# A graph network and a mixture of experts on one core: edge positions from f16 matmuls, table scatters without rings, and ScalarE and VectorE trading parts of the expert tiles

## The chip, the cores and the metric

The kernel runs on one core of one Trainium2 chip. The metric is the device time of one execution in microseconds (us). The core has five engines that run their own instruction streams and wait for each other by semaphores: TensorE (PE, matmuls into the PSUM banks), VectorE (DVE), ScalarE (ACT), GpSimd (POOL, which also issues the indirect DMAs, by an index for each of 128 partitions) and SyncE (SP, which issues plain DMAs).

## What is computed

A graph of 6250 nodes with 256 channels and 100,000 edges, sorted by `dst`, goes through three message-passing layers; then every node goes through the two best of six experts.

```python
edge_index = jnp.stack([src, dst])        # inside: dst = edge_index[0], src = edge_index[1]
def gnn(x):
    h = x @ W_in + b_in
    deg = jnp.maximum(segment_sum(ones_like(dst), dst, n), 1.0)[:, None]
    for l in range(3):
        agg = segment_sum(h[src], dst, n) / deg
        h = relu(agg @ W_agg[l] + h @ W_self[l] + b_hid[l])
    return h @ W_out + b_out
def ffn(f):                               # 6 experts of 256 -> 256 -> 256 -> 256, top 2
    ...
    return jnp.sum(sel * routing_weights[..., None], axis=2)
x = x + gnn(layernorm(x))
x = x + ffn(layernorm(x))
```

The names cross over: the kernel's target of an edge (`tgt`) is the `src` argument, and the edges are not sorted by it. So the kernel sorts them itself.

## The kernel before

**Sorting.** The 6250 nodes are 49 tiles of 128. The edges lie as 128 partitions of 784 columns. Each edge gets a slot, so that all edges of one target tile lie in one run of slots, and every run fills whole groups of 128; there are 833 such groups. First VectorE makes for each of the 49 tiles a 0/1 mask of the edges that belong to it and counts them by partition (L1121). A few tiny matmuls turn the counts into the base of each run in each partition. Then comes the layer norm of the input (L1147 to L1159). Then a loop over the 49 tiles gives each edge its slot: VectorE makes the mask again (L1173), runs a prefix sum along the 784 columns that starts at the base (L1191), GpSimd multiplies it by the mask (L523), and VectorE adds the product to the positions (L1178). While this loop runs, PE and ScalarE do the input layer: for each of seven bodies of seven tiles the normalised rows (L675), their transposes (L873), `W_in` (L907) and the first `W_agg` (L885).

**The slot table.** A table in slot order holds each edge's source node and its place in the tile. Two ways fill it at the same time. For the first 448 of the 784 columns, VectorE builds one-hots of the slot (L1229 and L1231, three instructions for a column) in a ring of 8, and PE adds their products into four banks (L925). The other 336 columns are written by indirect DMAs into a table in DRAM, one DMA of 128 words for a column (L535); ScalarE copies slots and records into two half rings of six columns ahead of them (L711, L712). SyncE then reads the DRAM table back, and VectorE adds it to the banks and decodes it (L1240 to L1255).

**The layers.** For each layer GpSimd gathers 128 source rows at a time (L554, 833 times), PE adds them by one-hot matmuls (L951), and VectorE adds the banks to the node rows (L1285). The finishing parts follow.

**The experts.** The rows of each expert are packed into 104 tiles of 128. For a tile GpSimd gathers 128 feature rows (L592), PE transposes them (L1054), multiplies by three weights (L1066, L1077), and GpSimd scatters the result (L617). The tiles are software-pipelined: in slot n PE transposes tile n, does the first product of n-1, the second of n-2 and the third of n-3. ScalarE takes the transposes (L811) and both hidden layers (L818) out of the banks; VectorE copies the tile's weights into a working buffer (`words_in`, L1489, 1796 words a partition, four buffers) and adds the last bias (`rows_in`, L1496). Eight tiles are one turn of the loop; at its start VectorE loads the eight expert numbers into registers, and GpSimd waits for the gathers and scatters of the turn, copies the next eight index columns (L601, L610) and goes on. `rows_in` waits until the scatters that read its output buffer have landed (`y_free`).

## Time and profile before

| | |
|---|---|
| time, median of 3 runs | 4770.13 us (4769.8 to 4778.36) |
| time of the profiled execution | 4762.45 us |
| its span in the trace | 4760.7 us |
| PE busy | 2991.3 us, 63% |
| DVE busy | 2499.6 us, 53% |
| ACT busy | 557.6 us, 12% |
| POOL busy | 3203.1 us, 67% |
| mean granted TensorE clock | 0.768 |

The time lies 1.75 us above the span. Three stages follow each other: the sorting and the slot table (up to about 814 us), the three layers (to about 4134 us for the gathers), and output layer, router and experts. Busy shares over the whole span mix these stages, so the rows below are taken from one stage each. A number after `x` is how many instructions a row merges; the bracket gives the idle time of the engine before the instruction and what ended it.

### The profile page before, as it was taken

Reading aid. Unit: us, or ns where it says so; the run is one execution under the profiler, and the core shown is the slowest. Engines: PE = TensorE matmul, PEld = TensorE weight load, DVE = VectorE, ACT = ScalarE, POOL = GpSimd, SP = SyncE. Lnnn points to the kernel's source line nnn. Section 1 sums busy time; section 2 is a strip of 40 time slices with the busy share of each in tenths; the row PEclk is TensorE's granted clock in tenths of the full one; section 3 lists DMA queues with packets and bytes.
Section 4 is the critical chain, followed back from the end, with each engine's and each line's share of the span. In section 5 each row is a group of like instructions: output and inputs, shape, how many; then the busy total and the mean of one; then the engine's idle time right before and its main releaser. Section 6 shows DMA issues by size and latency. Waiting matters only on the chain.

```text
span 4760.7 us, 59721 instructions
## 1 busy us (share of the span) xinstructions
PE 2991.3 (63%) x11724; PEld 2001.4 (42%) x11724; DVE 2499.6 (53%) x5331; ACT 557.6 (12%) x1623; POOL 3203.1 (67%) x3169
## 2 busy tenths in 40 slices
PE   3649951555666566666665666756656566577984
PEld 2513320333443434544343444533334343356883
DVE  9999951444444444444444444444444444466445
ACT  2500000000000001100000000200000000032542
POOL 1568876777777775577777777377777777405773
PEclk9879985777777677767777777777777777797997
DMA  2100000333333335333333333433333333621226
GB/s 95 41 0 0 0 0 16 105 104 104 105 104 104 105 104 86 106 104 104 104 105 104 104 104 101 91 105 105 105 105 105 105 105 105 128 93 34 77 78 203
DMA packets 211766, 422.77 MB, mean 89 GB/s; under 512 B 60352, under 2 KB 124608, under 8 KB 211744
## 3 DMA queue, kind: packets, MB, share of 16 engines
q0 software_dynamic: 140688, 355.18, 27.3%
q1 hardware_dynamic: 64672, 60.93, 3.9%
q10 hardware_dynamic: 6384, 6.42, 0.4%
q8 instruction: 7, 0.11, 0.0%
q14 instruction: 15, 0.12, 0.0%
HBM read 375.99 MB, written 46.34 MB: 89 GB/s over the span
## 4 chain that ended last, share of the span: by engine, by line
issue 27%; POOL 24%; PE 21%; DMA 16%; DVE 5%; DVEq 5%; POOLq 1%; SPq 1%; ACT 0%; ACTq 0%
POOL gath L554 15%; PE bank L951 13%; DMA gath<-g_rows,idx_ring 11%; POOL records L535 6%; DVEq L1268 4%; PE bank L1066 2%; POOL selfp L523 2%; PE bank L885 2%; DVE onehot L1275 2%; DMA records<-selfp 2%; PE bank L1077 1%; DVE acc L1285 1%; PE bank L958 1%; DMA hT_all<-expert_rows 1%; DMA gath<-features,onehot 1%
## 5 line engine op out<-in xcount | busy, mean ns | idle before, releaser
L554 POOL DMA_INDIRECT gath<-g_rows,idx_ring x2499 | 2378.9, 952 | 766.5 <-issue 577.3
L951 PE MATMUL bank<-gath,onehot 128*128 128x257 f32 x4998 | 1846.2, 509 | 1397.3 <-DVE onehot L1275 808.9
L951 PEld LDWEIGHTS bank<-gath,onehot 128*128 128x128 f32 x4998 | 1139.4, 249 | 2079.0 <-issue 1342.2
L1285 DVE TENSOR_TENSOR acc<-acc,bank 128x257 f32 x2499 | 1056.5, 423 | 1259.5 <-PE bank L951 1110.6
L1275 DVE TENSOR_TENSOR onehot<-bank,tables 128x1152 f32<-128x1152 f32 (+1 forms) x294 | 365.8, 1285 | 521.5 <-issue 521.5
L535 POOL DMA_INDIRECT records<-selfp x336 | 395.7, 1178 | 110.9 <-issue 91.4
L925 PE MATMUL bank<-selfp 128*128 128x512 f16 (+1 forms) x1792 | 355.5, 344 | 106.9 <-DVE selfp L1231 106.9
L742 ACT COPY selfp<-bank 128x256 f32 x147 | 54.7, 372 | 1939.2 <-PE bank L958 1939.2
L925 PEld LDWEIGHTS bank<-selfp 128*128 128x128 f16 x1792 | 141.0, 98 | 321.5 <-DVE selfp L1231 245.0
L1229 DVE TENSOR_SCALAR selfp<-gath,misc,tables 128x128 f16<-128x128 f16 x896 | 261.5, 361 | 0.0
L523 POOL TENSOR_TENSOR selfp<-selfp 128x784 f32<-128x784 f32 x49 | 113.5, 2317 | 178.3 <-DVE selfp L1191 178.3
L1231 DVE TENSOR_SCALAR selfp<-gath,misc 128x834 f16<-128x834 f16 x448 | 218.4, 487 | 0.0
L1066 PE MATMUL bank<-acc 128*128 128x128 f32 x1664 | 209.6, 280 | 5.6 <-DVE acc L1489 2.9
L1066 PEld LDWEIGHTS bank<-acc 128*128 128x128 f32 x1664 | 199.8, 196 | 6.9 <-ACT acc L811 3.3
L885 PE MATMUL bank<-wg,onehot 128*128 128x256 f32 (+1 forms) x784 | 180.0, 385 | 28.0 <-DVE selfp L1334 19.4
L885 PEld LDWEIGHTS bank<-wg,onehot 128*128 128x128 f32 x784 | 147.0, 192 | 53.4 <-issue 34.5
L958 PE MATMUL bank<-ws,misc 128*128 (+1 forms) x588 | 156.2, 389 | 0.0
L738 ACT COPY idx_ring<-tables 128x8 int32 x147 | 29.2, 199 | 1050.8 <-PE bank L951 1050.8
L592 POOL DMA_INDIRECT gath<-features,onehot x104 | 125.2, 1203 | 40.3 <-issue 19.8
L617 POOL DMA_INDIRECT expert_rows<-gath,onehot x104 | 122.4, 1177 | 33.3 <-issue 29.3
L1489 DVE COPY acc<-hT_all 128x1796 f32 x104 | 116.5, 1123 | 47.2 <-issue 28.8
L818 ACT ACTIVATE acc<-bank,acc 128x128 f32<-128x128 f32 x416 | 130.0, 363 | 96.3 <-PE bank L1066 96.0
(198 smaller groups left out, 1783.5 us busy)
## 6 DMA issues: line engine op xcount, KB each, us to landing
gath<-g_rows,idx_ring POOLq DMA_INDIRECT x2499, 2.7
g_rows<-gath SPq DMA_DIRECT2D x21, 896.0 KB, 4.1
hT_all<-expert_rows SPq DMA_DIRECT2D x14, 896.0 KB, 11.6
acc<-in_x SPq DMA_DIRECT2D x7, 896.0 KB, 11.1
misc<-in_x SPq DMA_DIRECT2D x7, 896.0 KB, 5.1
features<-gath SPq DMA_DIRECT2D x7, 896.0 KB, 4.1
out_rows<-selfp ACTq DMA_DIRECT2D x7, 896.0 KB, 9.2
records<-selfp POOLq DMA_INDIRECT x336, 2.5
```

The lines of the kernel that those rows point to most:

```text
L523: pool.tensor_tensor(cum, cum, masks[mask_of(b)], ALU.mult).then_inc(msk_ready, 1)
L535: pool.indirect_dma_start(rec_dram, bass.IndirectOffsetOnAxis(ap=slot_ring[:, b:b + 1], axis=0), rec_ring[:, b:b + 1], None).then_inc(scat ...
L554: pool.indirect_dma_start(gath3[:, b, 0:C], None, g_dram, bass.IndirectOffsetOnAxis(ap=idx_ring[:, b:b + 1], axis=0))\
L885: ins = pe.matmul(banks[G_BANK[q]][:, (t - a) * C:(t - a + 1) * C], hr4[:, t, k], wg[:, bass.ds(w * (KC * C) + k * C, C)], start=(k == 0), ...
L925: ins = pe.matmul(banks[2 * part + k][:, 0:z - a], p_lo[:, b, part], p_hi[:, b, a:z], start=False, stop=False, skip_group_check=True)
L951: pe.matmul(banks[bank_of(b)][:, 0:AW], onehot3[:, b], gath3[:, b], start=True, stop=True).then_inc(summed, 1)
L958: ins = pe.matmul(banks[5][:, 0:C], hs3[:, k], ws[:, bass.ds(l * (KC * C) + k * C, C)], start=(k == 0), stop=(k == KC - 1))
L1066: ins = pe.matmul(banks[2 + 2 * w + b % 2][:, m * P:(m + 1) * P], wbuf[b % WBUFS][:, at:at + P], src[b % 2][:, k * P:(k + 1) * P], start=( ...
L1229: nc.vector.tensor_scalar(p_lo[:, b, part], iota_h[:, 0:P], pos_lo[:, at], value[:, at], ALU.is_equal, ALU.mult)
L1231: nc.vector.tensor_scalar(p_hi[:, b], iota_h, pos_hi[:, at], None, ALU.is_equal).then_inc(p_ready, 1)
L1275: nc.vector.tensor_tensor(onehot3[:, a:z], iota_p.unsqueeze(1).to_broadcast([P, z - a, P]), slot_tgt[:, bass.ds(i * RING + a, z - a)].unsq ...
L1285: nc.vector.tensor_tensor(acc[:, row], acc[:, row], banks[bank_of(b)][:, 0:AW], ALU.add)\
```

## The change

- **Counts by PE.** The 49 masks are made without a sum (L1131 of the changed kernel), and PE multiplies them with a one-column selector in f16, so that row t of a bank holds the count of tile t for each of the 784 columns. ScalarE copies the counts out, and one prefix sum over the 784 columns for all tiles at once, with the run bases added, gives an offset for each tile and column. It is split into two f16 parts (below 1024, and the rest).
- **Positions by PE.** For each tile, PE multiplies a lower-triangular f16 matrix with the mask (the running count down the partitions) and adds the tile's offsets by a second matmul, in two halves of 392 columns. VectorE copies the sum out of the bank where the mask is set (`copy_predicated`, L1179). Scan, GpSimd product and sum of before are gone.
- **Order.** The layer norm of the input stands behind the positions and the scatter tables in VectorE's program, and so the input layer starts behind them.
- **Scatters.** 472 columns go through PE and 312 through DMAs. The 312 are written out one after another and read their slots and records from the tables themselves; ScalarE's ring copies are gone.
- **Experts.** `words_in` and the register loads move to ScalarE, `features_out` and both `hidden_out` to VectorE (ReLU as add and max).

```diff
+PE_COLS = 472
+MASKS = 10
+TWO = 64
+SEL = TWO + NT
+HCOLS = COLS // 2
+WSETS = 3
...
@@ gpsimd
-            with pool.Fori(0, BODIES) as i:
-                for b in range(BODY):
-                    pool.wait_ge(cum_ready, i * BODY + b + 1)
-                    cum = cums[cum_of(b)]
-                    pool.tensor_tensor(cum, cum, masks[mask_of(b)], ALU.mult).then_inc(msk_ready, 1)
...
-            with pool.Fori(0, SORT_STEPS) as i:
-                for b in range(SC_RING):
-                    h = b // SC_HALF
-                    if b % SC_HALF == 0:
...
-                        go(pool, sc_filled, i * 2 + (h + 1))
+            pool.wait_ge(sc_tables, 1)
+            for c in range(SC_COLS):
+                pool.indirect_dma_start(
+                    rec_dram, bass.IndirectOffsetOnAxis(ap=sc_slot[:, c:c + 1], axis=0),
+                    sc_rec[:, c:c + 1], None).then_inc(scattered[c % 2], 16)
@@ tensor
+            for t in range(NT):
+                pe.wait_ge(count_mask, t + 1)
+                for h in range(2):
+                    pe.matmul(banks[h][0:SEL, 0:HCOLS], one_column[:, NT - 1 - t:NT - 1 - t + SEL],
+                              masks[t % MASKS][:, h * HCOLS:(h + 1) * HCOLS],
+                              start=(t == 0), stop=(t == NT - 1)).then_inc(counted, 1)
...
+            for t in range(NT):
+                pe.wait_ge(mask_ready, t + 1)
+                if t >= WSETS:
+                    pe.wait_ge(pos_kept, 2 * (t - WSETS + 1))
+                for h in range(2):
+                    pe.matmul(banks[2 + 2 * (t % WSETS) + h][:, 0:HCOLS], lower_h,
+                              masks[t % MASKS][:, h * HCOLS:(h + 1) * HCOLS],
+                              start=True, stop=False)
+                for h in range(2):
+                    ins = pe.matmul(banks[2 + 2 * (t % WSETS) + h][:, 0:HCOLS],
+                                    select_h[0:SEL, t * P:(t + 1) * P],
+                                    offset_h[0:SEL, h * HCOLS:(h + 1) * HCOLS],
+                                    start=False, stop=True)
+                ins.then_inc(slots_summed, 1)
@@ vector
+            for t in range(NT):
+                dve.wait_ge(slots_summed, t + 1)
+                for h in range(2):
+                    if t > 0:
+                        dve.wait_ge(pos_kept, 2 * t - 1 + h)
+                    half = slice(h * HCOLS, (h + 1) * HCOLS)
+                    nc.vector.copy_predicated(pos_sum[:, half], mask_bits[t % MASKS][:, half],
+                                              banks[2 + 2 * (t % WSETS) + h][:, 0:HCOLS])                        .then_inc(pos_kept, 1)
+                    if h == 0 and t + 4 < NT:
+                        make_mask(t + 4, mask_ready)
...
-            def words_in(n, b, expert):
-
-                after(dve, y_done, n - 3)
-                after(dve, y_ready, n - 3)
-                nc.vector.tensor_copy(wbuf[b % WBUFS], experts[:, bass.ds(expert * WEXP, WEXP)])\
-                    .then_inc(words_ready, 1)
+            def features_out(n, b):
+                after(dve, fx_done, n + 1)
+                after(dve, h1_done, n - 1)
+                nc.vector.tensor_copy(fT[b % 2], banks[b % 2][:, 0:C]).then_inc(fx_ready, 1)
```

VectorE's program at the end of the positions, `selfp` being the scratch space in which masks and positions lie. Before, the last step of a turn of the loop:

```order
L1173 ISA
L1173 TENSOR_SCALAR selfp<-selfp,iota_f 128x784
L1191 REGISTER_ALU
L1191 SCALAR_TENSOR_TENSOR selfp<-selfp,base 128x784
L1178 TENSOR_TENSOR selfp<-selfp 128x784
L1182 REGISTER_ALU
L1182 COMPARE_AND_BRANCH
L1178 TENSOR_TENSOR selfp<-selfp 128x784
```

In the changed kernel, the last steps (from the 46th tile on there are no masks left to make):

```order
L1179 COPY_PREDICATED selfp<-selfp,bank 128x392 x2
L1131 TENSOR_SCALAR selfp<-selfp 128x784
L1179 COPY_PREDICATED selfp<-selfp,bank 128x392 x2
L1131 TENSOR_SCALAR selfp<-selfp 128x784
L1179 COPY_PREDICATED selfp<-selfp,bank 128x392 x9
L1185 TENSOR_SCALAR selfp<-selfp 128x784
```

A step of three 784-column instructions, with a GpSimd product between two of them, has become one mask and two predicated copies of 392 columns.

The second place is VectorE's program around the row statistics of the input (`BN_STATS`), which the input layer waits for. Before:

```order
L1142 COPY base<-bank 128x49
L1143 COPY run_end<-bank 49x1
L1147 BN_STATS misc<-acc 128x6 x49
L1153 BN_AGGR mv<-misc 128x2 x49
L1158 RECIPROCAL rstd<-rstd 128x49
L1159 SCALAR_TENSOR_TENSOR nmr<-mv,rstd 128x49
L1168 MEMSET selfp 128x784
```

In the changed kernel:

```order
L1219 TENSOR_TENSOR selfp<-selfp 128x312
L1220 ISA selfp<-selfp 128x624
L1193 BN_STATS misc<-acc 128x6 x49
L1199 BN_AGGR mv<-misc 128x2 x49
L1204 RECIPROCAL rstd<-rstd 128x49
L1205 SCALAR_TENSOR_TENSOR nmr<-mv,rstd 128x49
L1226 UNCONDITIONAL_BRANCH
L1226 ISA
L1232 ISA
L1232 TENSOR_SCALAR selfp<-gath,selfp,tables 128x128
```

The statistics stood ahead of the positions; now they stand behind the last scatter table (L1220) and right ahead of the one-hot loop (L1226, L1232).

The third place is one slot of an expert tile on VectorE, where `hT_all` holds the experts' weights and `bank` is PE's output. Before:

```order
L1489 ISA
L1489 COPY acc<-hT_all 128x1796
L377 REGISTER_ALU
L1496 TENSOR_TENSOR gath<-bank,acc 128x256
L1489 ISA
L1489 COPY acc<-hT_all 128x1796
```

In the changed kernel:

```order
L1509 TENSOR_TENSOR gath<-bank,acc 128x256
L378 REGISTER_ALU
L1491 COPY acc<-bank 128x256
L1499 TENSOR_SCALAR acc<-bank,acc 128x128 x4
L1509 TENSOR_TENSOR gath<-bank,acc 128x256
```

The copy of 1796 words has left VectorE; five instructions that read banks stand in its place.

## Rows read from the trace of the kernel before

**Rows 1.** Timeline, first 80 us: start us, duration us, engine, line, operation.

```profile
6.45 0.97 DVE L1121 TENSOR_SCALAR_CACHE_REDUCE selfp<-selfp 128x784 f16<-128x784 f16 x1
...
50.05 0.56 DVE L1124 TENSOR_SCALAR selfp<-selfp 128x784 int32<-128x784 int32 x1
...
56.92 16.11 DVE L1147 BATCH_NORM_STATS2 misc<-acc 128x6 f32<-128x256 f32 x49
...
78.94 3.55 ACT L675 ACTIVATE gath<-acc,nmr,rstd 128x256 f32<-128x256 f32 x7 [0.84 <-DVE nmr L1159]
```

**Rows 2.** Timeline, the loop over the positions and what follows it.

```profile
80.77 0.76 DVE L1173 TENSOR_SCALAR selfp<-selfp,iota_f 128x784 f16<-128x784 f16 x2 [0.16 <-DVE selfp L1169]
...
291.58 1.84 DVE L1191 TENSOR_TENSOR_SCAN selfp<-selfp,base 128x784 f32<-128x784 f16 x1
...
296.92 0.57 DVE L1205 TENSOR_SCALAR selfp<-selfp 128x784 int32<-128x784 f32 x1
...
303.21 0.51 DVE L1221 CUSTOM_DVE_ANT_0 selfp<-selfp 128x672 uint16<-128x672 uint16 x1
```

**Rows 3.** Timeline of the scatters, beside the one-hot loop and behind it.

```profile
500.14 1.28 POOL L535 DMA_INDIRECT records<-selfp  x1 [0.30 <-issue]
501.73 1.28 POOL L535 DMA_INDIRECT records<-selfp  x1 [0.30 <-issue]
...
800.56 0.97 POOL L535 DMA_INDIRECT records<-selfp  x1 [0.30 <-issue]
801.83 0.97 POOL L535 DMA_INDIRECT records<-selfp  x1 [0.30 <-issue]
```

**Rows 4.** Timeline, where the table is read back and the first layer begins.

```profile
807.15 1.03 DVE L1245 TENSOR_TENSOR selfp<-selfp 128x833 f32<-128x833 f32 x1 [141.75 <-DMA selfp<-records]
...
814.09 0.13 POOL L543 MEMSET gath<- 128x17 f32 x1 [11.30 <-DVEq L1258]
```

**Rows 5.** Timeline of the one-hot loop: its first instruction, PE's wait, its end, the decoding.

```profile
303.69 0.54 DVE L1229 TENSOR_SCALAR selfp<-gath,misc,tables 128x128 f16<-128x128 f16 x2
...
656.03 0.47 PEld L925 LDWEIGHTS bank<-selfp 128*128 128x128 f16 x4 [0.32 <-DVE selfp L1231]
...
658.93 0.64 DVE L1235 TENSOR_SCALAR selfp<-gath,run_end 49x833 f32<-49x833 f16 x1
...
662.93 0.69 DVE L1240 TENSOR_SCALAR selfp<-bank 128x512 f32<-128x512 f32 x1 [3.36 <-PE bank L892]
```

**Rows 6.** Timeline of PE, the end of the input layer.

```profile
194.63 3.08 PE L892 MATMUL bank<-zeros,ident 128*128 128x512 f32 x8 [0.46 <-ACT gath L661]
```

**Rows 7.** Windows: stretch us, its length, busy us of each engine, PEclk, DMA.

```profile
202.00:204.00 2.00, 0.00 (x0) 0.00 (x0) 2.00 (x2) 2.00 (x1) 2.00 (x1) 0.78 0.00 0
...
308.00:310.00 2.00, 2.00 (x11) 1.01 (x9) 2.00 (x8) 0.00 (x0) 1.53 (x2) 0.77 0.01 0
```

**Rows 8.** Groups by line: count, busy us, mean ns, idle before it and releaser.

```profile
L667 ACT COPY hT_all<-onehot 128x1792 f32 x6 | 10.1, 1687 | 1.2 <-ACT onehot L689 1.2
L1489 DVE COPY acc<-hT_all 128x1796 f32 x104 | 116.5, 1123 | 47.2 <-issue 28.8 <-DVE gath L1496 18.5
```

**Rows 9.** The chain that ended last: PE, one tile's slot and the next.

```profile
4486.83 1.79 PE bank L1066 x16
...
4489.70 1.79 PE bank L1066 x16
```

**Rows 10.** Timeline of GpSimd at the turns of the expert loop, and a small read of a bank.

```profile
4345.65 0.27 DVE L1455 TENSOR_SCALAR acc<-bank 128x104 int32<-128x104 f32 x1 [4.01 <-PE bank L1045]
...
4421.30 1.25 POOL L592 DMA_INDIRECT gath<-features,onehot  x1 [1.00 <-DVE gath L1496]
...
4552.68 1.53 POOL L617 DMA_INDIRECT expert_rows<-gath,onehot  x1 [0.30 <-issue]
...
4557.26 0.98 POOL L592 DMA_INDIRECT gath<-features,onehot  x1 [0.98 <-POOL onehot L610]
...
4583.39 0.98 POOL L592 DMA_INDIRECT gath<-features,onehot  x1 [0.97 <-POOL onehot L610]
```

More of the change, by code:

```diff
@@ L823, in act_slot, with words_in @@
-            def act_slot(n, b, first=0, last=WBUFS):
-                if first <= 0 < last:
-                    features_out(n, b)
-                if first <= 1 < last:
-                    hidden_out(n - 1, b - 1, 0, h1T, h1_done, h1_ready, h2_done)
-                if first <= 2 < last:
-                    hidden_out(n - 2, b - 2, 1, h2T, h2_done, h2_ready, y_done)
+            def words_in(n, b, expert):
+                after(act, y_done, n - 3)
+                after(act, y_ready, n - 3)
+                act.copy(wbuf[b % WBUFS], experts[:, bass.ds(expert * WEXP, WEXP)])\
+                    .then_inc(words_ready, 1)
@@ L832, in _, with load_experts @@
+            def load_experts(step):
+                _, which = nc.values_load_multi_w_load_instructions(
+                    tile_expert[:, bass.ds(step * UNROLL, UNROLL)],
+                    engines=(mybir.EngineType.Activation,), min_val=0, max_val=EXPERTS - 1,
+                    skip_runtime_bounds_check_because="the table was cut to this range")
+                return which
+            act.wait_ge(tables_ready, 1)
+            which = load_experts(0)
             for b in range(UNROLL):
-                act_slot(b, b, last=b + 1)
+                words_in(b, b, which[b])
@@ L834, in _ @@
             with act.Fori(0, ESTEPS - 1) as i:
+                which = load_experts(i + 1)
                 for b in range(UNROLL):
-                    act_slot((i + 1) * UNROLL + b, b)
-            for b in range(2):
-                act_slot(ETILES + b, b, first=b + 1)
+                    words_in((i + 1) * UNROLL + b, b, which[b])
             for i in range(BODIES):
@@ L1145, in row_stats @@
+            dve.wait_ge(pos_kept, 2 * NT)
+            slot_i, temp_j = (scratch[r].bitcast(I32) for r in range(5, 7))
+            link(nc.vector.tensor_scalar(slot_i, pos_sum, -1.0, None, ALU.add))
+            link(nc.vector.tensor_scalar(temp_j, slot_i, 7, None, ALU.arith_shift_right))
+            link(nc.vector.tensor_copy(pos_hi, temp_j))
+            link(nc.vector.tensor_scalar(temp_j, slot_i, P - 1, None, ALU.bitwise_and))
+            link(nc.vector.tensor_copy(pos_lo, temp_j))
             def row_stats(rows):
```

266 lines of the change are left out of this document (129 added, 137 removed).

## The prediction

> **What bounds the kernel now.** I read the page first, then the chain that ended last, then timelines of the two stages that the diff touches. The layers in the middle (814 to about 4134 us) are not touched, and I leave their time as it is.
>
> In the sorting stage one thing after another ends last. VectorE counts 49 masks, 0.89 us apart (6.45 to 50.05 us) [rows 1]. Statistics and scales of the input take 22.0 us (56.92 to 78.94) [rows 1]. The position loop takes 216 us (80.77 to 296.92), 4.4 us a tile, and the tables behind it 6.8 us (296.92 to 303.7) [rows 2]. The one-hot loop then takes 355.2 us for 448 columns, 0.793 us a column (303.69 to 658.93), with PE waiting 0.32 us for VectorE in each [rows 5]: VectorE sets that pace. But the loop does not end last. The scatters do: they run 1.59 us apart beside the one-hot loop and 1.27 us apart alone [rows 3], and when VectorE wants to decode it has waited 141.75 us for the table read from DRAM [rows 4]. The layers start at 814.09 [rows 4].
>
> The input layer runs beside the position loop, and PE is through with it, and with the four zero matmuls behind it, at 197.71 [rows 6]. That cover matters below.
>
> In the expert stage, PE's own pace is one tile in 2.87 us [rows 9], 23.0 us for a turn of eight. Six turns of GpSimd took 162.09 us (4421.30 to 4583.39), 27.0 us each [rows 10]. GpSimd is what lags: one scatter takes 1.53 us and a gather 0.98 [rows 10], because VectorE's 1.12 us copy of the weights [rows 8] falls into some of them.
>
> **Sorting, part by part.** Times are on the clock of the trace of before.
>
> *Counts.* A mask without a sum costs 0.38 us (two in 0.76) [rows 2], so 49 take 18.6 us from 6.4 us on and end at 25.0. PE's two matmuls of 392 columns for a mask are 784 columns; a one-hot column needs 1666 in less than 0.79 us with 0.32 us of waiting [rows 5], so 784 fit into the 0.38 us. At half the clock they would not, and the counts would end some 13 us later; I take the full clock and keep the 13 us for the range. Behind that stand a memset and the six table instructions of before (about 0.6 us each, as L1124 [rows 1]), 4.7 us, which cover ScalarE's copies of the counts; then one scan (1.84 us [rows 2]), a subtraction, four 784-column conversions and five tiny instructions, 6.1 us together; then the first mask and its matmuls, 1.2 us. The position loop starts at 37.
>
> *Positions.* The trace has no predicated copy. Reads of a bank took 0.27 us for 104 columns [rows 10] and 0.69 for 512 [rows 5], which makes 0.16 us plus 1.03 ns a column: 0.57 us for 392. Its bounds are half of the part that grows with columns (0.36 us) and the pace of the scan, 1.84 us for 784 [rows 2], or 0.92. I take 0.57, since source and output are like those of the reads of banks. A tile is two copies and a mask, 1.51 us; PE's 1568 columns take less. 49 tiles are 74 us (54 to 109), and the loop ends at 111.
>
> *Tables, statistics, input layer.* The tables take 6.8 us as before, to 118. Now the statistics come, 22.0 us, to 140. Only then can ScalarE start on the rows: the input layer has lost its cover and stands on the path with 118.8 us (78.94 to 197.71) [rows 1, 6]. PE will have been idle since 111; in the trace the granted clock was on its way from 2.4 to 1.2 GHz (0.78) about 5 us after PE's last matmul, and on its way back (0.77) about 5 us after the one-hot loop had begun [rows 7], so I add 2 us. PE reaches the one-hot loop at 261.
>
> *One-hot loop.* 24 columns more. Eight stand ready, 464 x 0.793 = 368 us follow, and it ends at 630. From there to the layers the decoding takes 4.0 us to the first read of a bank (658.93 to 662.93) [rows 5], four reads of 0.5 to 0.7, 2.5 us, and 6.9 us (807.15 to 814.09) [rows 4]: 13.4 us, so the layers start at 643.
>
> *Scatters.* 312 start at 119. Until 261 VectorE is mostly idle or reads statistics: 1.27 us each, 111 of them. The other 201 take 1.59, and the last is issued at 580. Table read and landing are done 50 us before VectorE asks. The rings cost nothing now: the gap of 0.30 us stands between scatters that wait for nothing, too [rows 3], so writing them out saves nothing on GpSimd. It only frees ScalarE, which is not late.
>
> The stage gains 814 - 643 = 171 us. The full 140 us that VectorE saves on the position loop are not in this as such: half of it pays for the input layer, and the rest comes because the wait of 141.75 us for the scatters goes.
>
> **Experts, part by part.** ScalarE loses its five reads of banks and gains a copy that takes it 1.69 us for 1792 words [rows 8]. VectorE loses 1.12 us and gains, by the line above, 0.43 + 4 x 0.29 = 1.6 us; with `rows_in`, 2.0 us of a slot of 2.87. Both fit, since every one of these results has a whole slot before PE needs it. GpSimd no longer meets the copy. Undisturbed it needs 2 x (0.98 + 0.30) = 2.56 us a tile and, at the end of a turn, 4.58 us from the last scatter to the next gather (4552.68 to 4557.26) [rows 10] where 1.28 would do: 23.8 us a turn, against PE's 23.0. I take 24.5, a little over both, since they still wait for each other: 2.5 x 13 = 32 us gained. The bounds are nothing, and 13 x 3.2 = 42.
>
> What speaks against this trade: the Trainium skill, "VectorE: DVE Perf Modes", in the comparison of VectorE and ScalarE, puts VectorE closer to SBUF and ScalarE closer to PSUM, so each engine gets the other's better operand. The rows agree in size, 1.69 against 1.12 us for the copy. By this rule the trade loses about 0.6 us a tile, 60 us in all, if the copy is on the path; by the rows it is not, because ScalarE has 1.2 us left in a slot.
>
> **The sum.** The profiled execution took 4762.45 us; 4762.45 - 171 - 32 = 4559. The median of the runs shown lies 7.7 us higher, their lowest value 7.4; I take half of that: **4563 us**.
>
> **The rivals.**
> - *The expert turns stay as they are.* ScalarE loads the registers at the start of a turn (VectorE idled 28.8 us before its copies in 13 turns, 2.2 each [rows 8]), then copies for 1.69 us. If that comes late for PE by 2 us a turn, or if VectorE, now in one line, holds the transposes back behind `y_free`, the gain goes: 4595. Against it: four weight buffers. Chance 0.14.
> - *The predicated copy is slow*, 0.92 us: 98 x 0.35 = 34 us later, 4597. Nothing in the trace excludes it. Chance 0.12.
> - *The predicated copy is quick*, 0.36 us, and the turns come to 23.8 us: 20 + 10 us less, 4533. The reads of banks that I have all go at 1.03 ns a column. Chance 0.08.
> - *The scatters end last again.* That needs (630 - 119) / 312 = 1.64 us each. Slightly above the 1.59 beside the one-hot loop, which however holds for only two thirds of them. At 1.8 us the last is issued at 681, and 12.3 us behind it (801.83 to 814.09 [rows 3, 4]) the layers start, 50 us later than forecast: 4613. Chance 0.06.
> - *The change is slower.* With nothing to hold GpSimd back, 312 scatters in a row could wait each for the one before, at twice the 1.27 us: the last at 911, the layers at 923, 109 us later than before, and with the experts' 32 us the time is 4843. This decides from 2.3 us a scatter on, where the layers start at 846 and the experts' gain is used up. Against it: scatters behind one another run at 1.27 us without a wait now [rows 3]. Chance 0.02.
>
> That the change does not do what it says holds for one part, the rings, and is in the sum.
>
> **How the numbers follow.** The forecast has 0.58. The range reaches from the quick copy to the slow scatters, 4530 to 4620; it leaves out the slower case and part of the two ends, and two rivals at once (4629). A difference under 0.2% (9.5 us) is about what a measurement of this kernel can't tell from none. All cases but the last are faster by over 2%: faster 0.97, same 0.01, slower 0.02.
>
> **What would show it.** Right: masks about 0.38 us apart at the start; predicated copies of about 0.57 us, and a position loop of about 74 us; PE idle from about 111 to 140, then the input layer alone; the first one-hot column at about 260, its loop ending at about 630 with the table long read; the first gather of the layers at about 645; turns of the expert loop of 24 to 25 us, GpSimd's transfers at 0.97 to 1.0 us, and no wait for ScalarE's copy on PE. Wrong: VectorE waiting for the table read; a one-hot pace other than 0.793; a granted clock of half in the input layer or the one-hot loop; PE waiting for `words_in`; or anything that differs in the layers by more than a few us, since I hold them fixed.

## The result, and the profile after

The changed kernel takes 4528.07 us (median of 4 runs, 4527.2 to 4529.71), the kernel before took 4770.26 us beside it (4 runs, 4769.8 to 4778.36): a ratio of 0.9492, with an interval from 0.948 to 0.9504. The forecast was 4563 us and its range began at 4530, so the time lies 2 us below the range. The direction was right and so were most of the steps; the gain was 35 us larger than forecast.

The page of the changed kernel begins with this (busy us and share of the span; then TensorE's granted clock in 40 slices, in tenths):

```profile
span 4527.7 us, 59954 instructions
...
PE 3067.5 (68%) x12110; PEld 2046.9 (45%) x12110; DVE 2384.7 (53%) x5772; ACT 556.4 (12%) x1100; POOL 3004.1 (66%) x3104
...
PEclk8999987777777768777777777867776776686997
```

**Where the time came from.** All of this is read from the two profiled executions, 4762.45 us before and 4529.71 after; a gather or scatter counts from its start. (The 4134 us named ahead for the end of the layers is where their last sums are done; the last layer gather of the kernel before starts at 4116.1.)

| stretch | before | after | difference |
|---|---|---|---|
| start to the layers' first memset | 814.09 [rows 4] | 625.65 | -188.4 (forecast -171) |
| memset to first layer gather | 3.6 | 1.5 | -2.2 |
| first to last layer gather | 3298.4 | 3292.8 | -5.6 (forecast 0) |
| last layer gather to first expert gather | 233.9 | 238.1 | +4.2 |
| first expert gather to last scatter | 348.6 | 307.2 | -41.4 (forecast -32) |
| last scatter to the end of the span | 62.0 | 62.4 | +0.4 |

**Sorting.** VectorE's timeline of the changed kernel: the step of the position loop, its end, the tables, the statistics and the start of the one-hot loop.

```profile
34.87 0.59 DVE L1179 COPY_PREDICATED selfp<-selfp,bank 128x392 f32<-128x392 int16 x1 [0.83 <-PE bank L870]
...
59.94 0.35 DVE L1131 TENSOR_SCALAR selfp<-selfp 128x784 f16<-128x784 f16 x1
60.20 1.06 DVE L1179 COPY_PREDICATED selfp<-selfp,bank 128x392 f32<-128x392 int16 x2
61.16 0.35 DVE L1131 TENSOR_SCALAR selfp<-selfp 128x784 f16<-128x784 f16 x1
...
93.90 0.57 DVE L1185 TENSOR_SCALAR selfp<-selfp 128x784 int32<-128x784 f32 x1
...
100.46 1.72 DVE L1193 BATCH_NORM_STATS2 misc<-acc 128x6 f32<-128x256 f32 x5
...
237.93 0.54 DVE L1232 TENSOR_SCALAR selfp<-gath,selfp,tables 128x128 f16<-128x128 f16 x2 [115.55 <-PEq L932]
...
612.34 0.63 DVE L1238 TENSOR_SCALAR selfp<-gath,run_end 49x833 f32<-49x833 f16 x1
...
618.72 1.03 DVE L1248 TENSOR_TENSOR selfp<-selfp 128x833 f32<-128x833 f32 x1
```

Read the first column, not the second. A step starts every 1.22 us (59.94, 61.16), although the mask lasts 0.35 us and each of the two copies 0.585 (the row of 1.06 us is two of them, which overlap): the first copy begins 0.26 us after the mask, before the mask's 0.35 us are over. The loop lies between 34.87 and 93.90, 59.0 us. VectorE then waits 115.55 us while the input layer runs, which has lost its cover as forecast. The last row is the addition of the table; before, it stood behind a wait of 141.75 us [rows 4], and now it follows with no bracket at all: the scatters don't end last any more. GpSimd's timeline says the same from its side, with the last of 312 scatters 63 us ahead of the layers:

```profile
101.41 1.14 POOL L545 DMA_INDIRECT records<-selfp  x1 [95.12 <-DVE selfp L1220]
102.86 0.96 POOL L545 DMA_INDIRECT records<-selfp  x1 [0.30 <-issue]
...
562.16 1.28 POOL L545 DMA_INDIRECT records<-selfp  x1 [0.30 <-issue]
625.65 0.13 POOL L553 MEMSET gath<- 128x17 f32 x1 [62.22 <-DVEq L1261]
```

The windows of the new sorting stage (stretch, length, busy us of PE, PEld, DVE, ACT, POOL, then the granted clock, the share of the DMA engines and GB/s; PEld is TensorE's weight load) show TensorE's idle time behind the positions and what its clock did:

```profile
36.00:94.00 58.00, 39.19 (x189) 15.42 (x187) 57.97 (x142) 0.00 (x0) 0.00 (x0) 0.99 0.00 0
94.00:123.00 29.00, 0.00 (x0) 0.00 (x0) 26.16 (x113) 2.14 (x4) 16.50 (x17) 0.53 0.02 1
123.00:127.00 4.00, 2.47 (x10) 1.89 (x11) 0.00 (x0) 3.98 (x9) 3.00 (x4) 0.50 0.02 0
127.00:238.00 111.00, 100.56 (x679) 91.05 (x678) 0.07 (x1) 80.23 (x161) 84.39 (x88) 0.99 0.17 50
```

With nothing to do from 94 on, TensorE is granted half its clock (1.2 GHz), and it starts the input layer so. But in those 4 us ScalarE is busy for 3.98 and TensorE for 2.47: the slow clock is not what the layer waits for, and the 2 us that the forecast added for it are not there.

**Experts.** Groups by line in the expert stage of the changed kernel (count, busy us and mean ns, then the idle time in front):

```profile
L1079 PE MATMUL bank<-acc 128*128 128x128 f32 x1664 | 205.1, 277 | 0.2 <-DVE acc L1491 0.2
L813 ACT COPY acc<-hT_all 128x1796 f32 x104 | 175.4, 1689 | 124.4 <-DVE gath L1509 122.7 <-issue 1.6
L1499 DVE TENSOR_SCALAR acc<-bank,acc 128x128 f32<-128x128 f32 x416 | 126.9, 347 | 67.5 <-PE bank L1079 67.5
L627 POOL DMA_INDIRECT expert_rows<-gath,onehot x104 | 103.4, 994 | 38.9 <-issue 30.8 <-DVE gath L1509 6.3 <-PE bank L1067 0.9
L602 POOL DMA_INDIRECT gath<-features,onehot x104 | 101.0, 971 | 40.2 <-issue 24.1 <-POOL onehot L620 8.7 <-DVE gath L1509 6.0
```

TensorE waits 0.2 us for VectorE in the products of 104 tiles; another 7.8 us, for gathers, lie in front of the first two tiles. The 307.2 us lie close to 104 x 2.87 = 298.5, TensorE's own pace [rows 9], and these 7.8. GpSimd's operations are at 0.97 and 0.99 us where [rows 10] have 1.25 and 1.53. GpSimd's timeline shows the end of a turn, its last scatter and the next gather, and the gather of the turn after:

```profile
4286.73 0.99 POOL L627 DMA_INDIRECT expert_rows<-gath,onehot  x1 [0.30 <-issue]
...
4290.58 0.98 POOL L602 DMA_INDIRECT gath<-features,onehot  x1 [0.98 <-POOL onehot L620]
...
4313.73 0.98 POOL L602 DMA_INDIRECT gath<-features,onehot  x1 [0.97 <-POOL onehot L620]
```

The end of a turn takes 3.85 us and a whole turn 23.15, hardly more than TensorE's 22.97 (eight tiles).

### The profile page after: what moved, and what is told of

It reads as the page before. It is cut to its first block, busy times and chain, and to the rows that moved or that the text cites. A ratio compares the mean times of both kernels' runs of the same rounds, so it can differ in the third digit from the quotient of the medians.

```text
span 4527.7 us, 59954 instructions
## 1 busy us (share of the span) xinstructions
PE 3067.5 (68%) x12110; PEld 2046.9 (45%) x12110; DVE 2384.7 (53%) x5772; ACT 556.4 (12%) x1100; POOL 3004.1 (66%) x3104
## 4 chain that ended last, share of the span: by engine, by line
PE 40%; issue 15%; DMA 15%; POOL 12%; DVE 8%; DVEq 7%; ACT 1%; POOLq 1%; SPq 1%; ACTq 0%
PE bank L964 17%; DMA gath<-g_rows,idx_ring 13%; POOL gath L564 12%; PE bank L938 8%; DVEq L1271 6%; PE bank L1079 4%; DVE onehot L1278 3%; PE bank L898 3%; PE bank L1090 2%; PE bank L971 1%; DVE selfp L1179 1%; PE bank L920 1%; DVE acc L1288 1%; PE bank L886 1%; DMA hT_all<-expert_rows 1%
## 5 line engine op out<-in xcount | busy, mean ns | idle before, releaser
L545 POOL DMA_INDIRECT records<-selfp x312 | 364.1, 1167 | 193.1 <-issue 98.0
L938 PE MATMUL bank<-selfp 128*128 128x512 f16 x1888 | 372.8, 342 | 0.0
L1232 DVE TENSOR_SCALAR selfp<-gath,selfp,tables 128x128 f16<-128x128 f16 x944 | 255.2, 318 | 115.5 <-PEq L932 115.5
L1234 DVE TENSOR_SCALAR selfp<-gath,selfp 128x834 f16<-128x834 f16 x472 | 209.6, 444 | 0.0
L813 ACT COPY acc<-hT_all 128x1796 f32 x104 | 175.4, 1689 | 124.4 <-DVE gath L1509 122.7
L1499 DVE TENSOR_SCALAR acc<-bank,acc 128x128 f32<-128x128 f32 x416 | 126.9, 347 | 67.5 <-PE bank L1079 67.5
L627 POOL DMA_INDIRECT expert_rows<-gath,onehot x104 | 103.4, 994 | 38.9 <-issue 30.8
L602 POOL DMA_INDIRECT gath<-features,onehot x104 | 101.0, 971 | 40.2 <-issue 24.1
L971 PEld LDWEIGHTS bank<-ws,misc 128*128 128x128 f32 x588 | 114.9, 195 | 17.1
```

Source lines behind the costliest of these rows:

```text
L545: pool.indirect_dma_start(rec_dram, bass.IndirectOffsetOnAxis(ap=sc_slot[:, c:c + 1], axis=0), sc_rec[:, c:c + 1], None).then_inc(scattere ...
L938: ins = pe.matmul(banks[2 * part + k][:, 0:z - a], p_lo[:, b, part], p_hi[:, b, a:z], start=False, stop=False, skip_group_check=True)
L971: ins = pe.matmul(banks[5][:, 0:C], hs3[:, k], ws[:, bass.ds(l * (KC * C) + k * C, C)], start=(k == 0), stop=(k == KC - 1))
L1232: nc.vector.tensor_scalar(p_lo[:, b, part], iota_h[:, 0:P], pos_lo[:, at], value[:, at], ALU.is_equal, ALU.mult)
L1234: nc.vector.tensor_scalar(p_hi[:, b], iota_h, pos_hi[:, at], None, ALU.is_equal).then_inc(p_ready, 1)
```

## The experiments

The ratios below are to runs of the kernel before on the same chip; stage lengths come from the profiled execution of each. The groups of runs differ a little, on one chip too (the kernel before has medians of 4758.6 to 4773.0), so times of different groups are compared by ratio.

**1. The two halves apart.** `e1_experts` is the kernel before with the expert trade alone, `e2_sort` the changed kernel with the trade taken back.

```diff
 e1_experts, on the kernel before:
-            def features_out(n, b):
-                act.copy(fT[b % 2], banks[b % 2][:, 0:C]).then_inc(fx_ready, 1)
+            def words_in(n, b, expert):
+                act.copy(wbuf[b % WBUFS], experts[:, bass.ds(expert * WEXP, WEXP)])\
+                    .then_inc(words_ready, 1)
 (and features_out and hidden_out on VectorE, as in the change)
```

> The kernel before with the trade in the expert tiles alone. If the two parts add up, the stage from the first gather to the last scatter of the experts falls from 348.7 to about 307 us and the time to about 4728; the sorting stays at 814 us. Rival: the trade pays only because something in the sorting or the layers changed as well; then the stage stays above 330 us.

> The changed kernel with the expert tiles of before. If the parts add up, the layers start at about 626 us as in the changed kernel, the expert stage takes about 349 us again, and the time is about 4569. The gathers of the three layers took 3302 us before and 3294 after: if that difference belongs to the sorting part, it is here too; if it is scatter between executions, it need not be.

Measured: 4718.41 us, ratio 0.9906 (0.9879 to 0.9933), expert stage 306.9 us; and 4554.33 us, ratio 0.9564 (0.9538 to 0.9589), layers from 625.4, expert stage 346.3. The two parts add up: 0.94 and 4.36% make 5.3%, against 5.1 to 5.2% for the change (ratios of 0.9492, 0.9476 and 0.9486 in three groups of runs). Within these intervals neither helps or hurts the other.

**2. The positions: overlap or short instructions?** The step of 1.22 us is either three instructions that overlap, or instructions that are shorter than the rows say. `e4_serial` makes each of the three wait for the one before; nothing is left out.

```diff
-                    if t > 0:
-                        dve.wait_ge(pos_kept, 2 * t - 1 + h)
+                    if t > 0 or h > 0:
+                        dve.wait_ge(pos_kept, 2 * t + h)
+                    if h > 0:
+                        dve.wait_ge(mask_ready, min(t + 5, NT))
...
+                        dve.wait_ge(pos_kept, 2 * t + 1)
```

> The changed kernel, with each predicated copy and each mask of the position loop waiting until the one before it has finished. In the changed kernel the durations in a step add up to 1.53 us (2 x 0.585 + 0.358), as the prediction had it, but steps start 1.22 us apart. Theory (instructions that follow each other on VectorE overlap, and the sum of durations counts the overlap twice): without overlap a step takes about 1.5 us, the loop 14 us more, the time about 4542. Rival (the loop's pace is set by PE or by the hand-over of the banks, and durations are drawn too long): the step stays below 1.3 us, time 4528 to 4532.

Measured: 4544.13 us, ratio 0.9534 (0.9521 to 0.9547), the layers from 652.9. VectorE's timeline of this run:

```profile
60.71 0.36 DVE L1131 TENSOR_SCALAR selfp<-selfp 128x784 f16<-128x784 f16 x1
61.18 1.29 DVE L1181 COPY_PREDICATED selfp<-selfp,bank 128x392 f32<-128x392 int16 x2
62.50 0.36 DVE L1131 TENSOR_SCALAR selfp<-selfp 128x784 f16<-128x784 f16 x1
```

The durations are those of the changed kernel; the steps start 1.79 us apart (60.71, 62.50) instead of 1.22. So the instructions do overlap where no wait stands between them. Serialised they cost even more than the sum of their durations (1.53), since another 0.03 to 0.11 us pass at each wait; that is why the layers start 27 us later and not 14.

**3. The rings.** `e7_rings` is the changed kernel with half rings filled by ScalarE, 26 turns of 12 columns, as the kernel before has them.

```diff
-            for c in range(SC_COLS):
-                pool.indirect_dma_start(
+            with pool.Fori(0, SORT_STEPS) as i:
+                for b in range(SC_RING):
+                    h = b // SC_HALF
+                    if b % SC_HALF == 0:
+                        go(pool, sc_filled, i * 2 + (h + 1))
...
+            act.wait_ge(sc_tables, 1)
+            for h in range(2):
+                fill_half(h, 0)
```

> The changed kernel with the rings of the scatters back (26 turns of 12, filled by ScalarE at the place in its program where they stood). The prediction held the rings to cost nothing: then 4528 us. Second reading: ScalarE reaches the filling only behind the input layer and the zeroing, at about 249 us, so the scatters start there and not at 101; 228 of them run beside the one-hot loop at 1.59 us, 84 alone at 1.27, the last at about 718, the layers start at about 730, and the time is about 4633.

Measured: 4617.36 us, ratio 0.9692 (0.9666 to 0.9719), two points worse than the changed kernel (0.9476 to 0.9492), some 95 to 103 us. ScalarE's timeline, and the first scatter:

```profile
237.81 0.37 ACT L692 COPY gath<-bank 128x256 f32<-128x256 f32 x1 [0.28 <-PE bank L928]
238.08 0.28 ACT L733 COPY bank<-iota_f 128x128 f32<-128x128 f32 x1
238.28 10.69 ACT L736 COPY acc<-zeros 128x12593 f32<-128x12593 f32 x1
248.87 0.20 ACT L742 COPY selfp<-selfp 128x6 int32<-128x6 int32 x1
...
250.06 1.43 POOL L558 DMA_INDIRECT records<-selfp  x1 [243.79 <-ACT selfp L743]
```

The filling (L742) stands in ScalarE's program behind the input layer and a clearing copy of 10.69 us, and the input layer now comes after the tables. The first scatter goes at 250.06 instead of 101.41, and the scatters end last again: the last is issued at 741.4 and the layers start at 753.4. (One scatter of this profiled execution stood for 28.8 us, no run says why; without it the scatters would have ended some 27 us earlier. The ratio comes from all timed runs.)

**4. What the trade in the experts takes away.** The theory was the hold: VectorE's copy of the words stops GpSimd's indirect DMAs while it runs. The first attempt kept the operation's place and changed its form, to a maximum of the words with themselves.

```diff
-                nc.vector.tensor_copy(wbuf[b % WBUFS], experts[:, bass.ds(expert * WEXP, WEXP)])\
+                words = experts[:, bass.ds(expert * WEXP, WEXP)]
+                nc.vector.tensor_tensor(wbuf[b % WBUFS], words, words, ALU.max)\
```

> The kernel before, with VectorE's copy of the expert's words written as the maximum of the words with themselves: two SBUF inputs, same result, same engine, same place. The instruction should grow from 1.12 to about 1.9 us. Theory (the copy holds GpSimd off while it runs): GpSimd's gathers and scatters fall to 0.97 to 1.0 us although VectorE is busier, and the expert stage falls to about 310 us, the time to about 4732. Rival (VectorE's time in the slot, or its register loads, was the cost): the stage stays at 349 us or grows, time 4770 or more.

Measured: 4850.28 us, ratio 1.018 (1.0153 to 1.0207), expert stage 439.7 us. The expectation failed: GpSimd's operations became longer. (The profiled execution is 54 us longer than the median; one scatter of its table stood for 58.4 us, ahead of the experts.) From the timeline of this run:

```profile
4574.25 2.03 DVE L1490 TENSOR_TENSOR acc<-hT_all 128x1796 f32 x1 [0.21 <-DVE gath L1497]
4574.58 2.56 POOL L592 DMA_INDIRECT gath<-features,onehot  x1 [0.30 <-issue]
```

The gather begins 0.33 us into VectorE's operation and ends 0.86 us behind it, close to its undisturbed 0.97: this form holds, too, and for longer. The Trainium skill, "SBUF — State Buffer", Who interferes with whom, says that a `tensor_tensor` with both inputs in SBUF contends with GpSimd's reads, but that it was not seen to stall DMAs, with an inferred reason. In this kernel it does stall them, 2.56 us against 0.97. The same section of the Trainium skill says that `copy` can hold the ports that VectorE shares with GpSimd, and that a `tensor_scalar` which also writes out its accumulator does not. The rows of gathers below agree with both: a median of 1247 ns beside the copy, 974 beside the other form.

The test was made again with a multiply by 1 and add of 0 that also writes out a running sum (`e6_accum`), and then with half of the words (`e10_half`, the other half keeping what the buffer held), because the whole takes VectorE 2.02 us instead of 1.12.

```diff
 e6_accum:
-                nc.vector.tensor_copy(wbuf[b % WBUFS], experts[:, bass.ds(expert * WEXP, WEXP)])\
+                nc.vector.tensor_scalar(wbuf[b % WBUFS], experts[:, bass.ds(expert * WEXP, WEXP)],
+                                        1.0, 0.0, ALU.mult, ALU.add, accum_out=topv[:, b:b + 1])\
 e10_half, in its place:
+                words = experts[:, bass.ds(expert * WEXP, WEXP // 2)]
+                nc.vector.tensor_scalar(wbuf[b % WBUFS][:, 0:WEXP // 2], words, ...
```

> The kernel before, where the VectorE copy of an expert's words (line L1489, 1123 ns) becomes a multiply by 1 and add of 0 with a running sum on the side, which reads one SBUF tensor and is estimated at 1.9 to 2.0 us (the length that the one-pass operation with two SBUF inputs had in the run before). Theory that the short copy held GpSimd's gathers and scatters, and that this longer form doesn't: those fall to 0.95 to 1.0 us, as in the run with the expert trade alone, and the expert stage, though VectorE is busier, comes to some 305 to 320 us instead of 348.7: some 4730 us. Rival, that VectorE's own time set the stage: GpSimd's operations stay at 1.25 to 1.9 us or become longer, the stage is at least 349 us, the time 4765 us or more, up to 4850 as with the two inputs.

> The kernel before, where the copy of an expert's words goes over one half of them alone (898 columns; the other half keeps what the buffer held) in the one-input form with a running sum, estimated at 1.0 us from the 2.02 us of the whole plus 0.08 us for reading the sum: VectorE's time per tile stays at the 1.1 us of the plain copy, and GpSimd's operations are held by none. Theory that the hold set the stage: GpSimd's operations at 0.97 to 0.99 us and the stage near 306 us (348.7 before), some 4717 us or a ratio of 0.991. Rival, that VectorE's time and its place in the turn set it: some 345 to 349 us and no change of the time.

GpSimd's gathers in the kernel before, in `e6_accum` and in `e10_half`, in this order (min/median/max ns, first and last start us):

```profile
L592 POOL DMA_INDIRECT gath<-features,onehot x104: 950/1247/1742, 4350.0 to 4684.1; - x104
```

```profile
L592 POOL DMA_INDIRECT gath<-features,onehot x104: 949/974/1028, 4345.8 to 4669.2; - x104
```

```profile
L592 POOL DMA_INDIRECT gath<-features,onehot x104: 949/974/1028, 4346.8 to 4651.3; - x104
```

The hold is gone in both. Counted over the 208 gathers and scatters of the stage: in the kernel before 91 last longer than 1.1 us, and every one of them overlaps a copy by VectorE in time (of the 117 shorter ones 28 do); in `e6_accum` 184 overlap the new form, and none lasts so long. But the whole stage took 345.4 us in `e6_accum` (4755.59 us, ratio 0.9993, 0.9983 to 1.0002), near its rival, and 326.1 in `e10_half` (4738.62 us, ratio 0.9959, 0.9944 to 0.9974), neither the 306 of the theory nor the 345 to 349 of the rival. Something else comes up from behind. The timeline of `e10_half` at the start of a turn shows it:

```profile
4495.81 0.42 DVE L1498 TENSOR_TENSOR gath<-bank,acc 128x256 f32<-128x256 f32 x1 [1.12 <-PE bank L1077]
...
4498.78 1.09 DVE L1490 TENSOR_SCALAR_CACHE_REDUCE acc<-hT_all 128x898 f32 x1 [2.55 <-PE bank L1077]
4498.90 0.37 ACT L811 COPY acc<-bank 128x256 f32<-128x256 f32 x1 [0.38 <-PE bank L1054]
...
4499.98 2.02 PE L1066 MATMUL bank<-acc 128*128 128x128 f32 x16 [1.12 <-ACT acc L811]
```

VectorE loads eight registers here and begins its copy only after 2.55 us without an instruction that counts as busy. The bracket names PE, but the load's own record, which is not counted as busy, fills most of the gap, and without the loads the copy starts 0.12 us behind `rows_in` (`e12_both`). The record (min/median/max ns, 13 turns):

```profile
L1503 DVEq TENSOR_LOAD <-onehot x13: 1848/2033/2099, 4351.3 to 4642.3; - x13
```

PE then waits 1.12 us. Its bracket names ScalarE, but ScalarE's copy had ended at 4499.27, 0.7 us earlier; VectorE's ended at 4499.87, 0.11 us before PE starts. It is the late words that PE waits for, once a turn. The last two runs put a fixed expert in place of the registers, which leaves out the choice of the expert: `e11_fixed` with the plain copy of before, `e12_both` with the form of `e10_half`.

```diff
-            which = load_experts(0)
+            which = [b % EXPERTS for b in range(UNROLL)]
...
             with dve.Fori(0, ESTEPS - 1) as i:
-                which = load_experts(i + 1)
```

> The kernel before with the expert of a tile fixed (the tile's number in its turn, modulo six) in place of the eight registers that VectorE loads at the start of a turn; the plain copy of all words stays. It leaves out the choice of the expert. Theory that the register loads cost 1.4 us a turn beside the hold: the stage falls by up to 18 us, to 331 to 340 (less than 18 if GpSimd, still held, sets the pace anyway), some 4745 us. Rival, that they are covered: 348 us and no change.

> The kernel before with the half copy in the one-input form, which holds nobody, and with the fixed expert and no register loads. It leaves out half of the words and the choice of the expert. Theory that hold and register loads together are what the trade takes away: the stage at 306 to 309 us like the trade alone, TensorE at 2.87 us a tile throughout and no stop at the turns, some 4717 us, a ratio of 0.991. Rival, that the remaining 19 us have to do with ScalarE's part or with the loop itself: some 326 us as with the half copy alone, 4737 us.

Measured: 4774.47 us, ratio 1.0003 (0.9994 to 1.0013), stage 350.7; and 4733.71 us, ratio 0.9913 (0.9893 to 0.9933), stage 307.3. Groups of `e12_both` in the stage, to be held against those of the changed kernel:

```profile
L1066 PE MATMUL bank<-acc 128*128 128x128 f32 x1664 | 204.4, 276 | 0.9 <-DVE acc L1490 0.9
...
L617 POOL DMA_INDIRECT expert_rows<-gath,onehot x104 | 103.1, 991 | 37.9 <-issue 29.8 <-DVE gath L1498 7.2 <-PE bank L1054 0.6
L592 POOL DMA_INDIRECT gath<-features,onehot x104 | 101.6, 977 | 40.2 <-issue 24.1 <-POOL onehot L610 7.8 <-DVE gath L1498 6.2
```

TensorE's waits in front of its transposes, in the stage of the kernel before and then of `e10_half`:

```profile
L1054 PE MATMUL bank<-ident,gath 128*128 128x128 f32 x208 | 42.5, 287 | 31.0 <-DMA gath<-features,onehot 30.8
```

```profile
L1054 PE MATMUL bank<-ident,gath 128*128 128x128 f32 x208 | 40.5, 277 | 7.9 <-DMA gath<-features,onehot 7.9
```

In `e11_fixed` these waits for gathers are 34.2 us, in `e12_both` 7.9. The waits in front of the products (L1066) are 5.6 before, 1.1 in `e11_fixed`, 16.2 in `e10_half` and 0.9 in `e12_both`. The four cases side by side, first expert gather to last scatter:

| | VectorE loads the registers | no register loads |
|---|---|---|
| words copied with the hold | 348.6 (before) | 350.7 (`e11_fixed`) |
| a form that holds nobody, half the words | 326.1 (`e10_half`) | 307.3 (`e12_both`) |

The table reads as three bounds, one behind the other: held GpSimd at about 349, VectorE's register loads at 326, PE at 307 (with GpSimd's undisturbed turn right beside it). Taking away the second alone gives nothing, the first alone 22.6 us, both 41.4. The lower row changes the form and the amount of words together; that the form alone frees GpSimd is shown by `e6_accum`, which copies them all, and a plain copy of half the words was not run. The trade takes away both (306.9 and 307.2). ScalarE still loads the registers in the changed kernel:

```profile
L817 ACTq TENSOR_LOAD <-onehot x13: 1743/1915/1992, 4157.6 to 4433.5; - x13
```

But the load runs beside ScalarE's copy and its idle time: one begins at 4295.68, under the copy that started at 4295.34 and lasts 1.69 us, and ends at 4297.65; the next copy starts at 4298.21, 2.87 us after the last as at every tile. In `e6_accum` VectorE's copies start 2.87 us apart within a turn, but the three intervals at a turn's start come to 10.8 us against 10.0 in `e10_half` and 8.6 in `e12_both`: beside the copy of 2.02 us the loads cost about 2.2 us a turn, beside the half one 1.4. That is most of the 38 us by which the stage of `e6_accum` is longer than that of `e12_both`; the rest was not taken apart.

**5. The layers, 16 us that nobody forecast.** From first to last layer gather the nine profiles with the new sorting took 3280 to 3293 us, the eight with the old one 3295 to 3306; the 16 us are those of `e6_accum` and `ctrl_after`, on one chip. 2499 gathers with a mean of 945 to 948 ns instead of 952 to 954 account for most of it. The theory was the order of slots in a run, by partitions before and by columns after; the edges were laid out the other way in both kernels, with the slow load that this takes.

```diff
-            sp.dma_start(edge_t, tgt.rearrange("(p c) -> p c", p=P)).then_inc(targets_in, 16)
+            with nc.allow_non_contiguous_dma(reason="edges by columns"):
+                sp.dma_start(edge_t, tgt.rearrange("(c p) -> p c", p=P)).then_inc(targets_in, 16)
 (and edge_s; on both kernels)
```

> The kernel before, with the edges laid out over the partitions with stride 1 instead of in blocks (edge c x 128 + p on partition p in place of edge p x 782 + c), which turns the order of the slots within each run from sorted by edge number to interleaved, or the reverse. The load is slow in this form, so only the layers' span (first to last layer gather) and the gathers' DMA time count. Slot-order theory: before gives slots in the order of the partitions, so this one interleaves them as the changed kernel does, and the layers go from 3298 to about 3280 to 3290 us, the gathers' DMAs from 953 to about 947 ns. Rival, that the difference comes with the program (its placement, its run): 3295 to 3299 us and 953 ns as before.

> The changed kernel with the edges laid out over the partitions with stride 1, so that its count by columns gives slots in the order of the edge numbers, as the kernel before has them. Slot-order theory: the layers come to 3295 to 3299 us and the gathers' DMAs to about 953 ns. Rival, that it comes with the program: 3280 to 3293 us and 946 to 949 ns, as the five runs with the new count have it.

> The changed kernel again, on the chip of these runs: 4528 us, the layers' span 3280 to 3293 us whichever theory holds; it gives the scatter of that span between runs of one program, against which the two runs with the other layout are to be read.

Measured: the layers took 3303.7 us in `e8_cp_before` (median gather 956 ns), 3287.1 in `e9_cp_after` (949), 3280.0 in `ctrl_after` (946), and 3296.2 (952) in `e6_accum`, which has the count of before, on the same chip. The two with the other layout, one execution each, are both 7 us longer than their kernels; nothing turned round. The slot-order theory falls, and the cause of the shorter gathers stays open. `ctrl_after` itself took 4509.94 us, a ratio of 0.9476 (0.946 to 0.9492).

**6. A better split.** The scatters end 63 us ahead, so columns can go back to them. `e5_456` gives 456 columns to the matmuls and 328 to the scatters.

```diff
-PE_COLS = 472
+PE_COLS = 456
```

> The changed kernel with 456 columns through PE and 328 by scatters, 16 moved. In the changed kernel the last scatter is issued at 562 us and the one-hot loop ends at 612. Theory (the one-hot loop ends last, 0.793 us a column, and scatters have 50 us to spare): the loop ends at 599.6, the scatters at 589, the layers start at 613, 12.7 us earlier, time about 4515. Rival (the scatters end last, or tie): no change or slower.

> The changed kernel with 456 columns by matmuls and 328 by scatters, again: 12.7 us under the changed kernel on the same chip (16 columns at 0.793 us). It loses that only if the layers now wait for the table, which in the first run had 20 us to spare.

> The changed kernel again on this chip, for comparison with the version of 456 columns: between 4508 and 4530 us as on the two chips before.

Measured: 4507.82 us, ratio 0.9458 (0.9445 to 0.9471), and beside the changed kernel on one chip 4499.48 us (4498.85 to 4502.2, ratio 0.9454, 0.9441 to 0.9467) against 4515.15 (4511.89 to 4517.57, ratio 0.9486, 0.9473 to 0.9499), five runs each: 15.7 us less, and the ranges don't touch. In that run the last scatter is issued at 586.3 and VectorE adds the table at 605.61 with no wait. This version beats both kernels.

## Why the prediction missed by 35 us

Its own terms, one by one, on the clock of the trace:

- **The position step (the step that failed).** "A tile is two copies and a mask, 1.51 us." Each duration was right: 0.585 us for a copy (forecast 0.57, inside bounds from 0.36 to 0.92), 0.36 for a mask. But I added them, and instructions on VectorE that don't wait for one another overlap here: 1.22 us a step, 59.0 us for the loop instead of 74. That is 15 of the 17 us by which the sorting stage was missed. The rows to see it were there: the counting masks last 0.97 us and start 0.89 apart [rows 1], and the one-hot loop has a pace of 0.793 us [rows 5] for three instructions whose mean durations sum to 1.21 (twice 361 ns and 487, from the page of the kernel before):

```profile
L1229 DVE TENSOR_SCALAR selfp<-gath,misc,tables 128x128 f16<-128x128 f16 x896 | 261.5, 361 | 0.0
...
L1231 DVE TENSOR_SCALAR selfp<-gath,misc 128x834 f16<-128x834 f16 x448 | 218.4, 487 | 0.0
```

`e4_serial` shows it from the other side: with a wait between each the overlap goes, and the layers start 27 us later.
- **Counts, tables, statistics.** Right. PE's counting matmuls hid behind the masks at full clock (1.00 from 6 to 25 us; end 24.8, forecast 25.0), the position loop started at 34.87 (37), the statistics took 22.0 us (100.46 to 122.48).
- **The input layer stands on the path.** Right: 118.3 us (122.48 to 240.74; forecast 118.8 and 2 us for the clock, which did not show).
- **One-hot loop and tail.** Right: 371.6 us (240.74 to 612.34; forecast 369), and 13.3 us from there to the layers (13.4). One reading behind it was off: the 0.32 us that I called PE's waiting are those of a weight load (PEld in [rows 5]); the trace of before shows no gap between the matmuls of this loop, whose ends are modelled.
- **Scatters off the path.** Right: from 101.4 to 562.2 (119 to 580). The rival that they end last again did not come.
- **The rings.** Wrong as it stood: "writing them out saves nothing on GpSimd. It only frees ScalarE, which is not late." In the order of before the gaps of 0.30 us [rows 3] speak for it, though no run tests it there; in the new order the filling stands behind the input layer. Left in, the rings would have cost some 95 to 103 us (`e7_rings`). The forecast was unhurt because the change had removed them; I judged a part by the old order that only works in the new one.
- **The expert turn.** The hold was right, the size was not: 41.4 us instead of 32. "I take 24.5, a little over both, since they still wait for each other" left 1.5 us a turn above PE's 23.0, and a turn came out at 22.97. Half of it was a misread row: the 4.58 us at the end of a turn, called undisturbed, begin with a scatter of 1.53 us, which is a held one; undisturbed they are 3.85, and GpSimd's turn 23.15, not 23.8. The other half, the waiting for each other, did not show. What the prediction did not count among the bounds of the kernel before is VectorE's register loads, which the trade moves to ScalarE, where they are hidden; the turn with only the hold gone is 24.3 us long (`e10_half`, PE's first products of two turns at 4402.64 and 4426.98). The rival that ScalarE's loads would come late for PE had the loads in view and the sign wrong.
- **The rule that spoke against the trade** (the Trainium skill, "VectorE: DVE Perf Modes", Specifications: VectorE is nearer to SBUF, ScalarE to PSUM) did not decide: ScalarE's copy takes 1689 ns against VectorE's 1123 [rows 8], and still the stage is shorter by 41 us.
- **The rest.** The layers, held fixed, gave 5.6 us here; the prediction had named a difference of more than a few us there as a sign of being wrong, and its cause stays open; the stretches around them took 2.4 back; and the median lay 1.6 us below the profiled execution, where the forecast had added 3.8.

In sum, 17.3 + 9.4 + 5.6 - 2.4 + 5.4 = 35.3 us, where 34.9 were missed; the difference is rounding and the distance between span and time. The time lies so little below the range that each of the four gains was needed for it, the unexplained one of the layers too; the range's lower end came from a quick copy, a cause that was absent.

## What to carry to other kernels

Price a loop by the spacing of starts, not by summed durations: look for a place in the trace where the same engine runs independent instructions, and take start to start. When a part of a change is judged as costing nothing, ask again in the order that the change makes, since an in-order engine's cheap work can stand behind something new. And when a stage has several bounds one behind the other, removing one shows only the distance to the next; take them away in pairs (a two by two table) before a share is given to any of them.

## What was not expected of the hardware

- An f32 operation of VectorE with two SBUF inputs (128 x 1796, 2.03 us) stretched an indirect DMA of GpSimd from 0.97 to 2.56 us; the one-input form with a running sum, 2.02 us long, left it at 0.97.
- Waits between VectorE instructions cost the overlap and something on top: 1.22 us a step without them, 1.53 for the summed durations, 1.79 with them.
- Loading eight registers (a record of 2.03 us) kept VectorE without work for 2.55 us (`e10_half`); in ScalarE's program a record of 1.92 us ran beside its copy and delayed no copy.
- The layer gathers became 4 to 7 ns shorter (of 952) in every run with the new count, whatever the order of the slots; no run says why.
